# Keep flags and the turned one-hot made by VectorE from destinations broadcast over the partitions

### What does this kernel compute?

```python
# layer 1
agg_sum = segment_sum(x[src], dst)
h_mean  = agg_sum / max(deg, 1)
hp      = relu(x @ W_pool + b_pool)
h_max   = where(deg > 0, segment_max(hp[src], dst), 0)
out1    = batch_norm(x @ W_self1 + h_mean @ W_neigh1)
out2    = batch_norm(x @ W_self2 + h_max  @ W_neigh2)
x       = layernorm(x + leaky_relu(out1 + out2))
# layer 2, 8 heads of 12
Q, K, V = x @ Wq + bq, x @ Wk + bk, x @ Wv + bv
Eh      = edge_attr @ We + be
score   = exp(clip((K[src] * Q[dst] / sqrt(12) * Eh).sum(-1), -5, 5))
x       = layernorm(x + segment_sum(V[src] * score, dst) / (segment_sum(score, dst) + 1e-6))
```

### Which lines change?

TensorE's four keep matmuls and their copy on ScalarE go. Instead the destinations of two groups, with the one before them, are loaded as a row that is broadcast over 96 partitions, and VectorE compares the row with itself, shifted by one edge. In the second pass TensorE's four matmuls that turn S, and their copy, go; a like row over 64 partitions is compared by VectorE with a number per partition (the window's base plus the partition's number). ScalarE's queue issues these loads, and those of `edge_attr`, which SyncE issued before; SyncE's row fetches of the second pass become one loop.

```diff
+        def load_ends_pair(eng, i, r, before):
+            b, first = r // 2 % 2, (i * R + r) * GE
+            many = TAIL if isinstance(i, int) and i * R + r == FULL else 2 * GE
+            to = near if before else near2
+            eng.dma_start(to[:, b, 0:many + 1] if before else to[:, b, 0:many],
+                          dst[bass.ds(first - before, many + before)].rearrange("(a c) -> a c", a=1)
+                          .to_broadcast([D if before else W, many + before])).then_inc(s_row[b], 16)
 # ScalarE, first pass
-                    act.wait_ge(s_scan, freed(i, r, 2))
-                    act.copy(xeC[0:D, r % 2, :], bank[0][0:D, :])
-                    act.copy(keepC[:, r % 2, :], bank[1][0:D, :]).then_inc(s_xec, 1)
+                    act.wait_ge(s_hpT, freed(i, r, 2))
+                    act.copy(xeC[0:D, r % 2, :], bank[0][0:D, :]).then_inc(s_xec, 1)
+                def next_ends(r):
...
+                        act.wait_ge(s_keep, ready(i, r - 1))
+                        load_ends_pair(act, i, r + 2, 1)
 # ScalarE, second pass
-                    act.wait_ge(s_T, ready(i, r))
-                    act.copy(stC[:, r % 2, :], bank[1][0:W, :]).then_inc(s_tc, 1)
+                def next_loads(r):
...
+                        act.wait_ge(s_tc, ready(i, r - 1))
+                        load_ends_pair(act, i, r + 2, 0)
+                        act.wait_ge(s_Te, ready(i, r - 1))
...
+                            load_pair(act, i, r + 2)
 # VectorE, first pass: its scan also waits for s_keep
+                def same_node(r):
+                    at = r % 2 * GE
+                    dve.wait_ge(s_row[r // 2 % 2], row_done(i, r, (16, 0)))
+                    dve.wait_ge(s_scan, freed(i, r, 2))
+                    pair = near[:, r // 2 % 2, :]
+                    dve.tensor_tensor(keepC[:, r % 2, :], pair[:, at + 1:at + 1 + GE], pair[:, at:at + GE],
+                                      ALU.is_equal).then_inc(s_keep, 1)
 # VectorE, second pass
+                def turned_one_hot(r):
+                    at = r % 2 * GE
+                    dve.wait_ge(s_row[r // 2 % 2], row_done(i, r, (16 * TURNS + 16, 16 * TURNS)))
+                    dve.wait_ge(s_EQ, freed(i, r, 2))
+                    dve.tensor_scalar(stC[:, r % 2, :], near2[:, r // 2 % 2, at:at + GE],
+                                      slots[:, bass.ds(i * R + r, 1)], 1.0, ALU.is_equal, ALU.mult).then_inc(s_tc, 1)
 # TensorE, first pass
-                    for j in range(J):
-                        last = pe.matmul(bank[1][0:D, j:GE:J],
-                                         keep[:, bass.ds(i * R + r, 1), j].to_broadcast([P, D]), identb[:, :],
-                                         start=True, stop=True)
 # TensorE, second pass: expand and aggregate wait for s_S2 instead
-                    pe.wait_ge(s_tc, freed(i, r, 1))
-                    pe.wait_ge(s_S2, ready(i, r))
-                    for j in range(J):
-                        last = pe.matmul(bank[1][0:W, j * P:(j + 1) * P], S[:, r % R, j, :], ident[:, :], start=True,
-                                         stop=True)
-                    last.then_inc(s_T, 1)
-                        last = pe.matmul(bank[4 + b][:, j * D:(j + 1) * D], stC[:, b, j * P:(j + 1) * P],
+                        last = pe.matmul(bank[4 + b][:, j * D:(j + 1) * D], stC[:, b, j:GE:J],
                                          qwin[:, b, :], start=True, stop=True)
 # SyncE, second pass
-                    if k % 2 == 0 and not (isinstance(i, int) and i * R + k < R):
-                        sp.wait_ge(s_T, freed(i, k + 1, R))
-                        load_pair(i, k)
```

More of the change, by code:

```diff
@@ L96, in build @@
         rel = sb("rel", [P, NG, 2, J])
-        keep = sb("keep", [P, NG, J], BF16)
+        small = sb("small", [P, 2 * NG])
+        row_no = sb("row_no", [W, 1])
         base_i = sb("base_i", [1, NG], I32)
@@ L124, in build @@
         ident = sb("ident", [P, P])
-        identb = sb("identb", [P, P], BF16)
         first_row = sb("first_row", [P, P])
@@ L151, in build @@
         shs = sb("shs", [D, 1])
-        small = keep[:, :, :].rearrange("p g j -> p (g j)").bitcast(F32)
+        slots = small[0:W, 400:400 + NG]
+        near = flat[0:D, NG * J:NG * J + 2 * (2 * GE + 4)].rearrange("p (b c) -> p b c", b=2).bitcast(I32)
+        near2 = flat[0:W, 6592:6592 + 4 * GE].rearrange("p (b c) -> p b c", b=2).bitcast(I32)
         lnst = small[:, 0:K7 * 6].rearrange("p (k c) -> p k c", k=K7)
@@ L221, in build @@
         s_x1T, s_x1c, s_kv, s_kvD, s_kvA = sem("s_x1T"), sem("s_x1c"), sem("s_kv"), sem("s_kvD"), sem("s_kvA")
-        s_idx2, s_S2, s_T, s_tc, s_EQ = sem("s_idx2"), sem("s_S2"), sem("s_T"), sem("s_tc"), sem("s_EQ")
+        s_idx2, s_S2, s_tc, s_EQ = sem("s_idx2"), sem("s_S2"), sem("s_tc"), sem("s_EQ")
+        s_keep, s_row = sem("s_keep"), [sem("s_row0"), sem("s_row1")]
         s_p1, s_p2, s_p3, s_clip, s_exp = sem("s_p1"), sem("s_p2"), sem("s_p3"), sem("s_clip"), sem("s_exp")
@@ L231, in build @@
         s_hp, s_hpc = sem("s_hp"), sem("s_hpc")
-        s_ends2, s_used2, s_edge2, s_kqv, s_kqvc, s_mask = (
-            sem("s_ends2"), sem("s_used2"), sem("s_edge2"), sem("s_kqv"), sem("s_kqvc"),
+        s_ends2, s_edge2, s_mask = (
+            sem("s_ends2"), sem("s_edge2"),
             sem("s_mask"))
@@ L283, in body_turn, with row_done, load_pair @@
             return (i + r // R) // BODY * BODY if isinstance(i, int) else i + r // SPAN * BODY
+        def load_ends_pair(eng, i, r, before):
[5 more added lines that the diff above has]
+                          .to_broadcast([D if before else W, many + before])).then_inc(s_row[b], 16)
+        def row_done(i, r, whole):
+            return landed(i, r, 16) + whole[r // 2 % 2]
+        ea_v = edge_attr[0:FULL * GE, :].rearrange("(g p j) c -> p g (j c)", p=P, j=J)
+        def load_pair(eng, i, r):
+            eng.dma_start(ea[:, r % R:r % R + 2, :, :].rearrange("p g j c -> p g (j c)"),
+                          ea_v[:, bass.ds(i * R + r, 2), :]).then_inc(s_ea[r % R // 2], 16)
         def fetch_number(eng, row, which, group, done):
@@ L383, in _ @@
             sp.wait_ge(s_zero, 1)
+            sp.wait_ge(s_rel, 1)
+            sp.dma_start(near[:, 0, 0:1], dst[0:1].rearrange("(a c) -> a c", a=1).to_broadcast([D, 1])).then_inc(s_row[0], 16)
+            sp.dma_start(near[:, 0, 1:2 * GE + 1], dst[0:2 * GE].rearrange("(a c) -> a c", a=1).to_broadcast([D, 2 * GE])
+                         ).then_inc(s_row[0], 16)
+            load_ends_pair(sp, 0, 2, 1)
             for i in range(NK):
@@ L432, in _ @@
                     load_ends(c, s_ends)
[L434 to L438, removed]
             sp.wait_ge(s_bn, 1)
@@ L442, in _ @@
             fetch_number(sp, side_row2, 1, SPAN - 1, s_number)
-            load_pair(0, 0)
-            load_pair(0, 2)
+            load_pair(sp, 0, 0)
+            load_pair(sp, 0, 2)
             def store_table(i, k0, k1):
@@ L463, in store_rows @@
                              ).then_inc(s_yout, 16)
-            def body(i, steps):
-                for k in steps:
-                    if k % 2 == 0 and not (isinstance(i, int) and i * R + k < R):
-                        sp.wait_ge(s_T, freed(i, k + 1, R))
-                        load_pair(i, k)
[L470 to L484, removed]
@@ L486, in _ @@
-            sp.wait_ge(s_kvtab, 16 * (NK + 1))
[L487 to L500, removed]
@@ L503, in _, with tile @@
[L503 to L511, removed]
+            def tile(n, which):
+                sp.wait_ge(s_number[which], n * 16 + (NUMBERED[which] + 16))
+                sp.sem_inc(s_tick, 1)
+                sp.wait_ge(s_spliced[which], n * BODY + SPLICED[which])
+                sp.sem_inc(s_tick, 1)
+                fetch_rows(sp, SP, side_row2, which, 0, P, kv_table, side2, s_fetched2)
@@ new lines, in _ @@
+            sp.wait_ge(s_kvtab, 16 * (NK + 1))
+            load_ends_pair(sp, 0, 0, 0)
+            load_ends_pair(sp, 0, 2, 0)
+            with sp.Fori(0, BODIES - 1) as n:
+                tile(n, 0)
+                fetch_number(sp, side_row2, 0, n * SPAN + (SPAN + SPAN // 2 - 1), s_number)
+                tile(n, 1)
+                fetch_number(sp, side_row2, 1, n * SPAN + (2 * SPAN - 1), s_number)
+            tile(BODIES - 1, 0)
+            tile(BODIES - 1, 1)
+            for pair in range(3):
+                store_rows(pair * 8, pair * 8 + 8)
@@ L523, in _ @@
                 with sp.Fori(0, NEC) as c:
-                    sp.wait_ge(s_used2, c + 1)
+                    sp.wait_ge(s_used, c + (NEC + 2))
                     load_ends(c, s_ends2)
@@ L547, in _ @@
                       allow_small_or_imprecise_dtypes=True).then_inc(s_iden, 1)
-            pool.wait_ge(s_iden, 4)
+            pool.iota(row_no[:, :], pattern=[[0, 1]], base=0, channel_multiplier=1,
+                      allow_small_or_imprecise_dtypes=True).then_inc(s_iden, 1)
+            pool.wait_ge(s_iden, 5)
```

(74 more changed lines are left out.)

### What does the profiler show before the change?

How to read it: one execution, slowest core, us unless ns; L and a number is a source line. 1 busy time by engine, 2 the same in 40 slices (tenths; PEclk the granted TensorE clock), 3 DMA queues, 4 the chain that set the end, 5 groups by cost and what they waited for, 6 DMA issues and landing times.

```text
span 4141.6 us, 125732 instructions
## 1 busy us (share of the span) xinstructions
PE 3824.6 (92%) x30300; PEld 3326.7 (80%) x30300; DVE 2289.2 (55%) x5932; ACT 1495.4 (36%) x4259; POOL 3019.7 (73%) x3185
## 2 busy tenths in 40 slices
PE   7989998999899899899799999999999999999998
PEld 6777787787787787787688888888888888888887
DVE  6555555555455455555645555555555555555676
ACT  3333333333333333333433333333333333333344
POOL 7777777777777777777367777677777777777776
PEclk9999999999999999999799999999999999999999
DMA  3222222222222212221144444444444444444444
GB/s 95 42 42 43 43 43 42 43 43 42 43 42 43 43 42 42 43 42 41 52 113 118 122 118 115 113 115 119 119 120 118 115 115 119 118 115 117 119 131 110
DMA packets 227529, 337.67 MB, mean 82 GB/s; under 512 B 89357, under 2 KB 175672, under 8 KB 226824
## 3 DMA queue, kind: packets, MB, share of 16 engines
q0 software_dynamic: 126688, 233.82, 23.1%
q1 hardware_dynamic: 95736, 96.07, 7.8%
q10 hardware_dynamic: 4400, 0.55, 0.1%
HBM read 322.97 MB, written 7.22 MB: 80 GB/s over the span
## 4 chain that ended last, share of the span: by engine, by line
SPq 30%; PE 29%; issue 21%; POOL 12%; DMA 4%; DVE 2%; ACTq 1%; ACT 1%; DVEq 0%; POOLq 0%
SPq L296 19%; POOL kvg L567 11%; SPq L292 9%; PE bank L1358 6%; PE bank L1369 5%; PE bank L1401 4%; PE bank L1418 4%; PE bank L1360 3%; DMA kvg<-in_x_dram,idx 2%; PE bank L1410 2%; SPq L437 2%; PE bank L1519 1%; PE bank L1538 1%; PE bank L1555 1%; PE bank L1528 1%
## 5 line engine op out<-in xcount | busy, mean ns | idle before, releaser
L567 POOL DMA_INDIRECT kvg<-kv_table,idx x1588 | 1503.6, 947 | 549.3 <-issue 418.1
L567 POOL DMA_INDIRECT kvg<-in_x_dram,idx x1577 | 1493.9, 947 | 497.4 <-issue 458.0
L898 DVE TENSOR_TENSOR_SCAN scan<-keepC,scan,bank 96x512 f32<-96x512 bf16 x403 | 514.1, 1276 | 457.0 <-PE bank L1369 425.0
L1358 PE MATMUL bank<-ident,kvg 128*96 128x128 f32 x3224 | 455.3, 287 | 147.7 <-DMA kvg<-in_x_dram,idx 67.3
L1188 DVE COPY qwin<-bank 64x96 f32<-64x96 f32 x403 | 100.6, 250 | 805.8 <-PE bank L1555 678.9
L1418 PEld LDWEIGHTS bank<-S,scanE 128*96 128x96 f32 x3224 | 339.0, 168 | 249.7 <-issue 239.2
L1358 PEld LDWEIGHTS bank<-ident,kvg 128*96 128x96 f32 x3224 | 393.9, 174 | 174.1 <-DMA kvg<-in_x_dram,idx 86.5
L654 ACT COPY scanE<-bank 128x384 f32<-128x384 f32 x403 | 192.7, 478 | 855.1 <-PE bank L1410 687.2
L1519 PE MATMUL bank<-ident,S 128*64 128x128 f32 x3224 | 469.7, 292 | 13.7 <-DVE S L881 13.5
L1538 PE MATMUL bank<-qwin,scan 64*128 64x96 f32 x3224 | 464.7, 285 | 0.0
L1369 PE MATMUL bank<-eaC,w_pool 97*96 97x512 f32 x806 | 447.8, 638 | 0.0
(11 more groups left out here) (172 smaller groups left out, 5193.6 us busy)
## 6 DMA issues: line engine op xcount, KB each, us to landing
ea<-in_edge_attr_dram SPq DMA_DIRECT2D x201, 384.0 KB
msg<-in_x_dram SPq DMA_DIRECT2D x3072, 0.4 KB
scanE<-kv_table SPq DMA_DIRECT2D x3072, 0.8 KB
kvg<-kv_table,idx POOLq DMA_INDIRECT x1588
kvg<-in_x_dram,idx POOLq DMA_INDIRECT x1577
msg<-in_x_dram ACTq DMA_DIRECT2D x1408, 0.4 KB
kv_table<-stage SPq DMA_DIRECT2D x6, 672.0 KB, 3.8
xN<-in_x_dram SPq DMA_DIRECT2D x6, 336.0 KB, 3.2
```

What stands on the lines that cost most here:

```text
L567: pool.indirect_dma_start(out=to[:, q, j, :], out_offset=None, in_=table, in_offset=bass.IndirectOffsetOnAxis(ap=idx[:, q, j:j + 1], axis= ...
L898: dve.tensor_tensor_scan(out=scan[:, r % 2, :], data0=keepC[:, r % 2, :], data1=bank[2 + r % 2][0:D, :], initial=scan[:, (r + 1) % 2, GE - ...
L1358: pe.matmul(bank[0][0:D, j:GE:J], xg[:, r % R, j, 0:D], ident[:, :], start=True, stop=True)
```

### How fast was the old version?

| | |
|---|---|
| time, median of 3 | 4150.38 us (4140.52 to 4152.87) |
| the profiled execution | 4143.35 us, its span 4141.6 us |
| busy share of the span | PE 92%, PEld 80%, DVE 55%, ACT 36%, POOL 73% |
| granted TensorE clock, mean | 0.949 |
| stretch 25 to 1994 us (first pass), 1969 us | PE 1805.41, DVE 1055.49, ACT 665.34, POOL 1476.49 us busy |
| stretch 2084 to 4142 us (second pass), 2058 us | PE 1953.99, DVE 1163.70, ACT 771.92, POOL 1503.61 us busy |

### What did the forecast say?

GpSimd's gathers were taken to bound both passes, so only its time standing for others could be won: 4150 - 57 (second pass) - 15 (first pass) = about 4078 us, range 4058 to 4130.

### Faster or slower?

The edit cost 20.4% of the run time.

The kernel after took 4993.02 us, median of 4 runs (4984.48 to 5000.13), against 4149.17 us before: a ratio of 1.2037, 95% interval 1.2009 to 1.2064. It is a fifth slower. The profiled execution took 4996.19 us, its span 4994.1 us.

What follows compares the result with a forecast made beforehand.

Steps and rivals of the forecast that it cites:

- the periods of TensorE, VectorE and ScalarE all stay below the four gathers' 5 us, and the pace becomes GpSimd's own: Both passes: TensorE and ScalarE lose work, VectorE gains 0.5 to 0.6 us a group, so GpSimd's gathers set the pace.
- Nothing in the change touches the gathers: Both passes: 1577 and 1588 GpSimd gathers keep their 947 ns and 0.30 us step, at least about 1,967 and 1,980 us.
- The strongest way to the other side: VectorE's new operations lengthen one gather in each of 806 groups, 0.95 to 1.24 us: 234 us, time about 4,312 us.
- The gain of 57 us in the second pass: Second pass: of 58 us GpSimd stood for others, mostly for messages made late by edge_attr, nearly all would go.
- The 15 us of the first pass: First pass: of 24 us GpSimd idled beyond its own step, 15 us would be won; splices and late rows stay.

### Why was the prediction wrong?

**The outcome and its main cause.** 4078 us was forecast with a chance of 0.84 for faster; the kernel took 4993. The cause is TensorE's granted clock in the second pass. It was 0.95 and became 0.50 for all 2816 us of the pass, so that a group took 6.98 us of TensorE in place of 4.61, although it had 8 matmul instructions fewer. 778 of the 852 us between the two profiled executions lie there.

**The step that failed: "the periods of TensorE, VectorE and ScalarE all stay below the four gathers' 5 us, and the pace becomes GpSimd's own".** TensorE's period became 6.98 us and set the pace. It had been taken as the old one less the removed 1.1 us, at the old clock. That was wrong twice:

- The removed matmuls had held the clock. With them alone cut from the kernel before, to one matmul of one column a group, its second pass ran at 0.50 and the whole took 4928.98 us in place of 4140.64.
- The change reads the turned one-hot as weights in every fourth element. In the kernel before, that slice alone changed made the weight load 327 ns in place of 188, the query matmuls about 2.1 us a group in place of 1.1, and the clock fell from 0.95 to 0.76; the kernel took 4930.6 us in place of 4137.09. This line of the diff was in plain sight, and the prediction doesn't speak of it.

Each is enough alone, and they don't add: with the turning matmuls put back but the stride kept, the kernel after took 4982.28 us, and with both undone 4255.16 us.

**"Nothing in the change touches the gathers".** Wrong, above all in the first pass. The strongest way to the other side was named, VectorE's new operations holding up the gathers, priced at 0.29 us on one gather of every group of both passes, 234 us. The mechanism was right and the count too large: the mean gather of the first pass went from 947 to 991 ns, which is 69 us, about 0.33 us on each of the 206 gathers that a comparison lengthened, in 403 groups. With one of the comparison's two SBUF inputs put in PSUM, the mean was 947 ns in place of 986 and the gathers of the first pass ended at 1997 us in place of 2054. In the second pass of the kernel after, the gathers grew by 14.5 us only and GpSimd was waiting anyway.

**The gain of 57 us in the second pass** was the removal of GpSimd's stalls behind late `edge_attr` loads. TensorE's waits for `edge_attr`, 74.5 us before, are gone from the trace after, but a TensorE slowed to 1.2 GHz does that by itself: with the loads left as they were and the turning matmuls cut from the kernel before, they were 1.8 us. With the clock lost GpSimd waits 918.8 us for messages. With the clock nearly back (0.92, the turning matmuls in and the weights side by side) the `edge_attr` waits were gone too, and yet GpSimd waited 85.6 us for messages, against 90.4 before, while TensorE now waited 80.4 us for VectorE's one-hot S (13.5 before). So no run shows the 57 us. VectorE's new operation took 764 ns in that run, for 489 in the kernel after; what GpSimd's waits would be with the shorter one isn't known.

**The 15 us of the first pass** were to come out of GpSimd's idle time there, and didn't: it was 500.6 us, against 497.4 before, and 501.7 with the gathers back at 947 ns.

**What stays open.** The runs show that in this kernel less matmul work, or the same work with slower weight loads, lets the clock fall. Why it does isn't settled by them. The Trainium skill (TensorE: Matmul & The Clock Gate, "What's actually happening") says that activity releases the throttle; the trace agrees in so far as 24 matmuls of 448 columns, put into the second pass of the kernel after at two places, brought 2.4 GHz each time. But being busy in the profile was not enough: TensorE was recorded busy for 2811.88 of 2816 us at 1.2 GHz. The run that cut the turning matmuls from the kernel before, and the one that changed its slice, were run once each and compute with wrong values; their losses of 788 and 793 us are far above the 16 us between the extremes of the kernel before. The stride put right without the turning matmuls, in the kernel after, wasn't run; the kernel before without those matmuls, whose weights lie side by side, speaks for a second pass of about 2824 us, about as long as that of the kernel after (2816). Of the 118 us that are left with both undone, the profiled execution puts 61 in the longer gathers of the first pass (1555.2 us busy, 1493.9 before) and 55 in those of the second (1558.2, 1503.6 before).

### What carries over to other kernels?

When TensorE is nearly always busy and its granted clock is high, its small matmuls can be part of what keeps it there, as they were here: before taking some away, price the change at the low clock too, and look at the granted clock of each stretch after it. Check the slice of every operand that is loaded as weights, since a stride of four fp32 cost 138 ns a load here at 2.4 GHz, and much more through the clock. Where GpSimd's gathers set the pace, a new VectorE operation isn't free because VectorE has room; give a `tensor_tensor` an input in PSUM, or expect a gather that begins under it to end some 0.8 us after it. A long gather in the trace before is worth a look at what VectorE did when it began.

### What did the runs show of the hardware that was not expected?

- TensorE can stay at 1.2 GHz for 2816 us with hardly a gap in its work. After 24 matmuls of 448 columns (48 instructions, 21 us) it ran at 2.4 GHz, and one or two groups later it was down again.
- One slice of weights, side by side or in every fourth element, decided between 4137 and 4931 us with the same instructions.
- The clock has more than one resting pattern: 0.95 (before), 0.76 (before, strided), and 0.50 (before without turns, after). In the middle one the groups had operations at both levels, and a group took about 7 us as well (2826 us over 403 groups).
- A VectorE `tensor_tensor` on two SBUF inputs lengthened the GpSimd indirect DMAs that began under it, from 0.94 to as a rule up to 1.47 us; with one input in PSUM, and the same length of output, it didn't (205 began under it, mean 942 ns).
- A `tensor_scalar` from SBUF to SBUF lengthened them as well: in the second pass of the kernel after, 73 of the 82 gathers above 1.02 us had begun under it.
